# A relational graph convolution: per-node counts brought to the partitions by SyncE's transfers, not by TensorE's transposes

**Profile.** One profiled execution on the slowest core, in us unless ns is written; L12 is line 12 of the kernel. 1 busy time (PEld: TensorE's weight loads), 2 busy tenths in 40 slices (PEclk: granted clock), 3 DMA queues, 4 the chain that ended last, 5 costly groups with the idle time before them and its releaser, 6 DMA issues.

```text
span 1232.4 us, 15301 instructions
## 1 busy us (share of the span) xinstructions
PE 708.8 (58%) x4294; PEld 601.9 (49%) x4294; DVE 723.8 (59%) x2325; ACT 413.3 (34%) x846; POOL 769.3 (62%) x821
## 2 busy tenths in 40 slices
PE   0154756657556776656646575463655656566566
PEld 0144545446445565535546464463644545455455
DVE  5555666667755665445556555554646554555568
ACT  3673233233232333324233242332423333242240
POOL 7366665666666666666666666666666666666630
PEclk9986767667777686876867677677776777787778
DMA  7365111111111111111111111111111111111110
GB/s 234 101 166 134 47 48 43 48 48 49 50 45 50 48 49 50 47 49 49 47 47 50 49 47 49 50 48 47 49 50 49 47 50 48 49 49 47 48 32 9
DMA packets 51608, 71.42 MB, mean 58 GB/s; under 512 B 13843, under 2 KB 36662, under 8 KB 51526
## 3 DMA queue, kind: packets, MB, share of 16 engines
q0 software_dynamic: 25632, 52.55, 16.3%
q1 hardware_dynamic: 25894, 17.90, 5.2%
HBM read 63.99 MB, written 6.40 MB: 57 GB/s over the span
## 4 chain that ended last, share of the span: by engine, by line
DVE 39%; another core or an unknown queue 33%; PE 12%; issue 9%; DVEq 2%; ACT 1%; ACTq 0%
DVE ring L1006 10%; DVE onehot L992 8%; PE acc L1465 6%; DVE x_all L1089 5%; DVE fin L1041 4%; DVE blk L1047 3%; PE fin L1499 2%; PE zp L1488 1%; PE acc L1472 1%; PE acc L1469 1%; DVE x_all L1079 1%; DVEq L980 1%; PE zp L1507 1%; DVE ring L1016 1%
## 5 line engine op out<-in xcount | busy, mean ns | idle before, releaser
L499 POOL DMA_INDIRECT hg<-h_table,src_i x777 | 742.0, 955 | 409.0 <-issue 206.3
L1465 PE MATMUL acc<-onehot,hg 128*128 128x104 f32 (+2 forms) x1602 | 437.4, 390 | 94.0 <-issue 57.4
L1465 PEld LDWEIGHTS acc<-onehot,hg 128*128 128x128 f32 x1602 | 312.5, 242 | 146.3 <-issue 77.5
L1488 PE MATMUL zp<-ident,ring 1*116 1x1 f32 x400 | 45.5, 230 | 343.8 <-ACT hT L619 292.9
L1006 DVE TENSOR_TENSOR ring<-ring,acc 128x512 f32 x267 | 181.4, 679 | 102.7 <-remote 83.7
L992 DVE TENSOR_SCALAR onehot<-iota,key_f 128x104 f32<-128x104 f32 (+2 forms) x801 | 232.3, 313 | 12.1 <-issue 3.9
L1469 PE MATMUL acc<-onehot,ones_bf 128*128 128x104 bf16 (+2 forms) x801 | 216.4, 270 | 7.4 <-issue 7.3
L1089 DVE SCALAR_TENSOR_TENSOR x_all<-fin,inv,x_all 116x128 f32<-116x128 f32 x400 | 137.3, 343 | 137.3 <-remote 136.8
L1488 PEld LDWEIGHTS zp<-ident,ring 1*116 1x116 f32 x400 | 42.7, 204 | 356.9 <-issue 356.9
L619 ACT ACTIVATE hT<-zp 128x116 f32<-128x116 f32 x50 | 13.4, 268 | 573.8 <-DVE fin L1041 536.5
L1499 PE MATMUL fin<-w_sb,blk 128*116 128x128 f32 x864 | 157.8, 329 | 11.3 <-DVE blk L1253 7.9
(11 more groups left out here) (145 smaller groups left out, 347.3 us busy)
## 6 DMA issues: line engine op xcount, KB each, us to landing
hg<-h_table,src_i POOLq DMA_INDIRECT x777
out<-x_all SPq DMA_DIRECT2D x53, 58.0 KB
x_all<-in_x SPq DMA_DIRECT2D x7, 384.0 KB, 3.7
h_table<-h_all SPq DMA_DIRECT2D x7, 384.0 KB
h_all<-h_table SPq DMA_DIRECT2D x5, 504.0 KB
x_all<-in_x SPq DMA_DIRECT2D x5, 504.0 KB
w_sb<-in_L_gnn_W SPq DMA_DIRECT2D x1, 512.0 KB
h_all<-h_table SPq DMA_DIRECT2D x1, 448.0 KB
```

The costliest lines, as they stand in the source:

```text
L499: nc.gpsimd.indirect_dma_start(out=hg[:, slot_of(t), :], out_offset=None, in_=x if g < XG else table, in_offset=bass.IndirectOffsetOnAxis( ...
L1465: nc.tensor.matmul(both[:, 0, :, a:e], hg[:, slot, :], hot.rearrange("p (r n) -> p r n", r=R), start=(j == 0), stop=(j == n - 1), skip_gro ...
```

**Old kernel.**

| | before |
|---|---|
| median of 3 runs | 1237.91 us (1232.0 to 1238.05) |
| profiled execution, time / span | 1234.17 / 1232.4 us |
| TensorE busy, instructions | 708.8 us (58%), 4294 |
| VectorE busy | 723.8 us (59%), 2325 |
| ScalarE busy | 413.3 us (34%), 846 |
| GpSimd busy | 769.3 us (62%), 821 |
| mean granted TensorE clock | 0.757 of full speed |
| DMA, mean | 58 GB/s, 51608 packets |
| chain that ended last: VectorE / unknown releaser / TensorE / ScalarE | 39% / 33% / 12% / 1% |

**Computes.**

```python
h = jnp.maximum(_layernorm(x, axis=-1), 0.0)
x_j = h[src]
out = h @ W_root + bias
for r in range(num_rels):
    m = (edge_type == r).astype(x.dtype)
    msg = x_j @ W[r] * m[:, None]
    agg = jax.ops.segment_sum(msg, dst, num_segments=n)
    cnt = jax.ops.segment_sum(m, dst, num_segments=n)
    out = out + agg / jnp.maximum(cnt, 1.0)[:, None]
return x + out
```

**Modification.** SyncE fetches each block's counts: as soon as the block is summed, and the last use of `cnt` is over, eight transfers read 116 words of partition 0 of the ring each and write them to one column of `cnt`, one word to a partition. TensorE's transposes and ScalarE's copy are gone. ScalarE's clear of the counts' slot, and VectorE's inversion, wait for the transfers; TensorE's root product waits for `own_sb` alone. SyncE's loop over the stores is unrolled, with a block's fetch ahead of the store of the block before it. The last four blocks (`tail_counts`) keep their transposes.

```diff
-        cntT = zp[0:BLK, P:P + R]
...
-        cnt_T, cnt_sb, inv_step = sem("cnt_T"), sem("cnt_sb"), sem("inv_step")
+        cnt_in, inv_step = sem("cnt_in"), sem("inv_step")
...
+            def fetch_counts(b):
+                at = (b % RING) * BLK
+                sp.wait_ge(summed, b + 1)
+                if b:
+                    sp.wait_ge(inv_step, INV_STEPS * b)
+                for r in range(R):
+                    sp.dma_start(cnt[:, r:r + 1], ring[0:1, 1, r, at:at + BLK]).then_inc(cnt_in, 16)
+
             def store(b, n):
                 sp.wait_ge(y_ready, b + 1)
-                sp.dma_start(out[bass.ds(b * BLK, n), :],
-                             x_all[0:n, bass.ds(b, 1), :].rearrange("p a f -> p (a f)")).then_inc(stored, 16)
-
-            with sp.Fori(0, BLOCKS - 1) as b:
-                store(b, BLK)
+                sp.dma_start(out[b * BLK:b * BLK + n, :], x_all[0:n, b, :]).then_inc(stored, 16)
+
+            for b in range(BLOCKS - 1):
+                if b < ENDB:
+                    fetch_counts(b)
+                if b:
+                    store(b - 1, BLK)
+            store(BLOCKS - 2, BLK)
             store(BLOCKS - 1, LASTN)
...
-            def counts_to_sbuf(b):
-                act.wait_ge(cnt_T, b + 1)
-                if not static(b):
-                    act.wait_ge(inv_step, INV_STEPS * b)
-                nc.scalar.activation(cnt[:, :], cntT, ACT.Copy).then_inc(cnt_sb, 1)
-
             def clear(b, slot, a):
 
                 if a:
-                    act.wait_ge(cnt_T, b + 1)
+                    act.wait_ge(cnt_in, 16 * R * (b + 1))
...
                         if q == 4:
-                            counts_to_sbuf(b)
                             clear(b, slot, 1)
...
                 def without_flag():
-                    dve.wait_ge(cnt_sb, b + 1)
+                    dve.wait_ge(cnt_in, 16 * R * (b + 1))
...
-            def count_transposes(b):
-                at = (b % RING) * BLK
-                pe.wait_ge(summed, b + 1)
-                pe.wait_ge(own_sb, b + 1)
-                for r in range(R):
-                    last = nc.tensor.transpose(cntT[:, r:r + 1], ring[0:1, 1, r, at:at + BLK], ident[0:1, 0:1])
-                last.then_inc(cnt_T, 1)
-
...
             def root_of(b):
-                pe.wait_ge(cnt_sb, b + 1)
+                pe.wait_ge(own_sb, b + 1)
...
-                        if q == 3:
-                            count_transposes(b)
```

**After the run.** Slower: a run takes 2.0% more time than it did.

The kernel after took 1259.58 us (median of 8 runs, 1256.94 to 1261.6), the kernel before 1235.69 us (8 runs) in the same comparison: a ratio of 1.0195, 95% interval 1.0174 to 1.0215. It is 24 us slower.

What follows compares the result with a forecast made beforehand. VectorE was taken to set the pace where the change acts. 12 us saved for sums, 10 lost to the clock, 7 saved for the copy and 5 lost to crowding gave about 4 us less: 1234 us, range 1210 to 1262.

Steps and rivals of the forecast that it cites:

- an earlier start of the sums: TensorE's fifth group of sums, after the removed transposes: 0.1 to 0.4 us a block, 5 to 20 us, 12 us counted saved.
- a slower TensorE clock: TensorE starts 0.8 us later after its idle stretch and speeds up later: about 0.2 us each, 10 us lost.
- 7 us for the copy: VectorE's waits for ScalarE's copy go, some 20 us over the run; a third kept, about 7 us saved.
- the price of the transfers: SyncE's queue: 46,400 four-byte packets at 40 ns, 2.3 us of 16 engines a block, hidden; 5 us lost to crowding.
- 11.8 us of slack: Between the last sum in at 611.03 and the old transposes' start at 622.84; the transfers should be hidden there.
- crowding: Loss put down beside the added transfers, otherwise taken as hidden: 5 us over the run.
- The rival that was named: Eight transfers over 1.5 us each in turn overrun slack 1 us a block, holding ScalarE's clear: 1288 us; slower overall 0.29.
- VectorE sets the pace: Where the change acts, one iteration takes some 22 us; TensorE's fifth sums need one-hots VectorE makes only after the block.

**Why the prediction was wrong.**

**The cause.** Eight small transfers a block on SyncE's queue delay TensorE's results, which VectorE waits for, and that costs more than twice what taking the transposes away gives. With the transposes and the copy taken out and nothing fetched the kernel took 0.9896 of the kernel before (1238.15 against 1250.66 us); with the eight transfers added and the transposes kept 1.0211; with the stores' loop unrolled alone 0.999. The change measured 1.0195 in the first comparison and 1.0132 in a second. Its 1259.58 us lie inside the stated range (1210 to 1262 us), but 4 us less than before were forecast and 24 us more came.

**The gain was forecast about rightly, partly by luck.** The forecast was 12 us from an earlier start of the sums, 10 us lost again to a slower TensorE clock and 7 us for the copy: 9 us. Measured without transfers: 12.5 us. Its parts were not all as forecast. In the block that was read after the change the sums start 0.10 us after their one-hot, just as before, so nothing came from there in this block. The loss to the clock is there: without the transposes the 128x184 matmuls of the sums took 437 ns each on average, and 413 ns with them (stores unrolled in both); 48% and 38% of the sums' large matmuls started at the lower level of the granted clock (1.2 GHz). What that cost of the kernel's time was not separated. The waits for ScalarE's copy are gone, but they differ between traces with the transposes: 12.9 us in 700 us of the trace before, 3.9 us in the whole run with the stores' loop unrolled. VectorE's waits for TensorE's results fell by 19.9 us in all (446.3 to 426.4 us) while over 160 us of them moved to the root product; why they fell is open.

**The step that failed is the price of the transfers.** It was worked out as 46,400 packets at 40 ns, 2.3 us of 16 busy DMA engines a block, hidden in 11.8 us of slack, with 5 us put down for crowding, for which no row was given. Measured on one chip: 1267.63 us with eight transfers of rows and 1238.15 us with none, 29.5 us. Three things were wrong with it.

- *The packets are not where the cost lies.* Eight transfers that wrote 116 words each in one row of one partition, 3,200 packets in the run instead of 48,000, took 1.0143 of the kernel before (1.0123 to 1.0164), 2.5% more than with no transfers. The change itself, with all its packets, took 1.0132 (1.0105 to 1.0159) on a second chip and 1.0195 in the first comparison, so the packets may cost nothing or up to 0.5%. A packet was also priced too high: the 48,000 added ones took 1.7 points of the engines' span, about 8 ns each and not 40.
- *The number of transfers costs.* The same counts moved as one transfer of 8 rows took 0.9966, so one transfer a block costs 0.7% over none (0.9896), and eight cost 2.5%. On one chip the change, with eight, took 20.3 us more than that run with one: about 0.06 us for each of the seven further ones in 50 blocks. The issue of the eight alone took SyncE 6.9 us in a block that the trace shows (5.1 us in most).
- *Slack until the data are needed is not the measure.* The data were in time: ScalarE's clear had no idle time before it (0.0 us over its 100 instructions; 5.3 us, once, when the change was run again). What the transfers touch is TensorE's results beside them. VectorE's busy time is the same with eight transfers of rows and with none (724.7 and 724.0 us); its idle time is 541.0 and 512.9 us, and this difference is nearly all of the 28.8 us between the two executions. In two of their blocks that begin alike, VectorE waited 8.95 and 8.49 us for the root product, and TensorE took its loads and matmuls mostly 1.4 and mostly 0.7 us apart. Over the whole run the wait before the root product is 263.6 us with the transfers and 206.8 us without.

The slack itself was misread too, to no effect. The transfers start after the block's last addition to the ring, and the prediction took the one that ends at 611.03; the block is summed one addition earlier, at 608.73 (the line below, of the trace before), so 14.1 us were there and not 11.8.

```profile
608.04 0.69 DVE L1006 TENSOR_TENSOR ring<-ring,acc 128x512 f32 x1
```

**The rival that was named did not happen.** The prediction's way to a slower kernel was that each transfer takes over 1.5 us in turn and ScalarE is held before its clear. SyncE issued the eight in 5 to 7 us together and ScalarE was not held. The sign was that of the rival, the mechanism was another.

**What bounds the kernel was misread.** The prediction said that VectorE sets the pace. A third of the chain of waits before had an unknown releaser. In the trace before VectorE was idle for 508.6 of 1232.4 us, and 418.2 of these stand before the four places where it takes up a result of TensorE. After the change the largest such wait stands before the add of the root product (162.3 us of 750 us), an instruction that has nothing but TensorE's product to wait for; with the transposes out and nothing fetched it is 140.4 us, so it comes from taking the transposes out, and the transfers add to it. So TensorE's results bound these stretches, though its records end early: in one block the root product's matmuls are recorded until 618.08, and VectorE could add it at 624.58. The Trainium skill, page "Perfetto Trace Analysis", section "Tensor Engine Instruction (MATMUL, LD_WEIGHTS)", says that the end of a matmul in a profile is computed, and that the semaphore is updated only once PSUM has acknowledged the data. This trace agrees that the recorded end is not when others may go on; it shows 6.5 us between the two. Read so, the 97.4 us that VectorE waited before its terms and the 81.4 us before its blocks from 400 to 1100 us of the trace before would have warned that a delay of TensorE's results may not be hidden.

**Open.** What in a transfer delays TensorE's results (its issue, its descriptors, its completion) was not separated, nor what holds them back where nothing is fetched. GpSimd's gathers, which TensorE also waits for, were not slower: their packets took 128 ns on average with the transfers added and 129 ns without. The mean granted clock fell with the change (0.726 against 0.757 in the first comparison, 0.720 against 0.740 to 0.748 in the second). But with the transfers added and the transposes kept it was 0.743 (0.745 without them), 40% of the sums' large matmuls started at the lower level (38% without), and the loss was as large, so the clock alone is not it. The executions read here are recorded ones; whether the recording itself has a part in holding TensorE's reports back was not tested. Nor is it known why the first comparison gave a larger loss than the second.

**What to carry to other kernels.**

Price a small transfer by its being there before its bytes or packets, and bundle: here one transfer of 8 rows cost 0.7% where eight cost 2.5%. That the data are there long before they are needed does not make a transfer free; ask which engine's results are due beside it. Where the profile names no releaser, look up in the program what the waiting instruction can wait for: here it left only TensorE, whose results were not out when its records ended. And read an engine's clock where it works: the mean over the run stayed (0.745 and 0.747) while its large matmuls went from 413 to 437 ns.

**What the runs showed that was not expected.**

- TensorE's results can become visible long after their recorded end, with no counts being fetched: with the transposes out and nothing fetched VectorE waited 8.49 us for a root product. The reports then come in a bunch: that product, the relation product before it and the groups of sums on both sides were reported within 0.21 us (613.27 to 613.48 us), as four such reports were in a block after the change (624.45 to 624.66 us).
- In such a stretch TensorE takes its loads and matmuls in even steps: 608.26, 608.97, 610.36, 611.08, 611.78 and 612.49 us, so 0.7 us or twice that. What sets the step was not found. With the transposes kept such steps are all but absent.
- Eight transfers a block of 116 words to 116 partitions, 120 packets each, took 1.0132 of the kernel before on one chip, and eight of the same words to one partition, 8 packets each, 1.0143 on another: fifteen times the packets cost little or nothing there.
